# The rotated queries of the next tile handled by halves, one per step, and the last two expert blocks issued in another order

### What does this kernel compute?

```python
# cross attention of layer 0: 2 x 1024 queries, 16 heads, 64 rope columns each
q_c = q @ W_dq
q_rope = _rope((q_c @ W_qr).reshape(b, lq, H, R).transpose(0, 2, 1, 3), lq)
...
scores = (einsum('bhqd,bkhd->bhqk', q_nope, k_nope) + einsum('bhqr,bkr->bhqk', q_rope, k_rope)) * scale
scores = where(good[:, None], scores, NEG)          # a band of 9 keys by segment id
out = einsum('bhqk,bkhd->bqhd', softmax(scores), v).reshape(b, lq, H * HD) @ W_o
...
# mixture of experts of layer 0: 16 experts of width 352, the best 6 of each token
for e in range(E):
    y = y + cw[:, e:e + 1] * (silu(h @ w_gate[e].T) * (h @ w_up[e].T) @ w_down[e].T)
```

### What was edited?

Each of the sum, the rounding and the low half of the next tile's rope is done in two calls of eight heads. The two sums and roundings stand in steps 1 and 2 (they stood together in step 2), the two low halves in steps 2 and 3. TensorE turns the first eight heads of the next tile in step 3 right after the head products; it did so after the turn of the probabilities and the value product. VectorE's waits are for the half concerned. At the end of the experts TensorE does the down product of block 108 before the up products of block 110, and the turn of block 109 between them; the lists of the other engines for the experts stay as they were.

```diff
@@ SyncE
-            sp.wait_ge(rope_h, NT)
-            sp.wait_ge(rope_l, NT)
+            sp.wait_ge(rope_h, 2 * NT)
+            sp.wait_ge(rope_l, 2 * NT)
@@ TensorE
             def rope_turn(t, a):
-                pe.wait_ge(rope_l, t + 1)
+                pe.wait_ge(rope_l, 2 * t + a + 1)
...
                     heads_pe(t + 1, g)
                     if g < 2:
                         rope_pe(t + 1, g)
+                    if g == 3:
+                        rope_turn(t + 1, 0)
                 if row_tile(m, 2) is not None:
                     token_rows(row_tile(m, 2))
...
                     values(m - 3)
                 if m in RANK_AT:
                     ranks(RANK_AT[m])
-                if g == 3 and t + 1 < NT:
-                    rope_turn(t + 1, 0)
                 if m >= 4:
                     outputs(m - 4)
...
-            for b in range(NBLK):
-                if b + 1 < NBLK:
-                    expert_up(b + 1, slots[b + 1])
-                if b + 2 < NBLK:
-                    slots[b + 2] = slot_of(b + 2)
-                    turn_rows(b + 2)
+            for b in range(NBLK - 2):
+                expert_up(b + 1, slots[b + 1])
+                slots[b + 2] = slot_of(b + 2)
+                turn_rows(b + 2)
                 turn_hidden(b)
                 if b > 0:
                     expert_down(b - 1, slots.pop(b - 1))
-            expert_down(NBLK - 1, slots.pop(NBLK - 1))
+            expert_down(NBLK - 3, slots[NBLK - 3])
+            turn_hidden(NBLK - 2)
+            expert_up(NBLK - 1, slots[NBLK - 1])
+            expert_down(NBLK - 2, slots[NBLK - 2])
+            turn_hidden(NBLK - 1)
+            expert_down(NBLK - 1, slots[NBLK - 1])
@@ ScalarE
-            def rope_act(t):
-                act.wait_ge(rope_sum, t + 1)
+            def rope_act(t, a):
+                hs = slice(8 * a, 8 * a + 8)
+                act.wait_ge(rope_sum, 2 * t + a + 1)
                 if t > 0:
-                    act.wait_ge(tr_mm, tr_at["turn", t - 1, 1] + 1)
-                act.activation(rhl[:, :, 0, :], rot, ACT.Copy).then_inc(rope_h, 1)
+                    act.wait_ge(tr_mm, tr_at["turn", t - 1, a] + 1)
+                act.activation(rhl[:, hs, 0, :], rot[:, hs, :], ACT.Copy).then_inc(rope_h, 1)
...
-                    if g == 2:
-                        rope_act(t + 1)
+                    if g in (1, 2):
+                        rope_act(t + 1, g - 1)
                     if g == 3:
                         rope_copy(t + 1, 0)
@@ VectorE
             def rope_dve(t, a):
-                need(dve, rope_h, t)
-                need(dve, rope_l, t)
+                if t > 0:
+                    dve.wait_ge(rope_h, 2 * t + a - 1)
+                    dve.wait_ge(rope_l, 2 * t + a - 1)
@@ GpSimd
-            def rope_sum_pool(t):
-                pool.wait_ge(q_free, q_at["rope", t, 1] + 1)
-                pool.tensor_tensor(rot, rt1, rt2, ALU.add).then_inc(rope_sum, 1)
-
-            def rope_low_pool(t):
-                pool.wait_ge(rope_h, t + 1)
-                pool.tensor_tensor(rhl[:, :, 1, :], rot, rhl[:, :, 0, :], ALU.subtract).then_inc(rope_l, 1)
+            def rope_sum_pool(t, a):
+                hs = slice(8 * a, 8 * a + 8)
+                pool.wait_ge(q_free, q_at["rope", t, a] + 1)
+                pool.tensor_tensor(rot[:, hs, :], rt1[:, hs, :], rt2[:, hs, :], ALU.add).then_inc(rope_sum, 1)
+
+            def rope_low_pool(t, a):
+                hs = slice(8 * a, 8 * a + 8)
+                pool.wait_ge(rope_h, 2 * t + a + 1)
+                pool.tensor_tensor(rhl[:, hs, 1, :], rot[:, hs, :], rhl[:, hs, 0, :], ALU.subtract).then_inc(rope_l, 1)
...
-                if t + 1 < NT and g == 2:
-                    rope_sum_pool(t + 1)
-                    rope_low_pool(t + 1)
+                if t + 1 < NT:
+                    if g in (1, 2):
+                        rope_sum_pool(t + 1, g - 1)
+                    if g in (2, 3):
+                        rope_low_pool(t + 1, g - 2)
                 for k in range(3):
                     if m - 4 - k in SCORES_AT and BATCHES[SCORES_AT[m - 4 - k]][1] == 2:
                         place_batch(SCORES_AT[m - 4 - k], 4 * k, 4 * k + 4)
```

More of the change, by code:

```diff
@@ L1294, in _ @@
                 heads_act(0, g)
-            rope_act(0)
+            rope_act(0, 0)
+            rope_act(0, 1)
             rope_copy(0, 0)
@@ L2120, in place_batch @@
                     place(a + i // TOPE, i % TOPE)
-            rope_sum_pool(0)
-            rope_low_pool(0)
+            for a in range(2):
+                rope_sum_pool(0, a)
+            for a in range(2):
+                rope_low_pool(0, a)
             for m in range(STEPS):
```

### What did one profiled run look like?

How to read it: one execution, slowest core, us unless ns; L and a number is a source line. 1 busy time by engine, 2 the same in 40 slices (tenths; PEclk the granted TensorE clock), 3 DMA queues, 4 the chain that set the end, 5 groups by cost and what they waited for, 6 DMA issues and landing times.

```text
span 2077.2 us, 39689 instructions
## 1 busy us (share of the span) xinstructions
PE 1834.4 (88%) x13029; PEld 1085.9 (52%) x13029; DVE 1225.5 (59%) x2650; ACT 875.3 (42%) x1774; POOL 809.9 (39%) x659
## 2 busy tenths in 40 slices
PE   2575999989889389999999999996569989999998
PEld 1334666656656156666666666664434434444443
DVE  7854787877776333343333333331785677777776
ACT  3435777777776134344444444442232222212211
POOL 3102336554565533443344334432101334544542
PEclk6697999999999789999999999998789999999999
DMA  5313558667675266666666665544200346565554
GB/s 196 111 61 106 174 172 176 186 160 186 155 173 133 55 176 167 143 148 169 141 158 144 149 167 113 97 90 69 97 35 4 114 143 199 166 209 198 192 183 162
DMA packets 149136, 294.82 MB, mean 142 GB/s; under 512 B 40432, under 2 KB 77936, under 8 KB 144688
## 3 DMA queue, kind: packets, MB, share of 16 engines
q1 hardware_dynamic: 97968, 157.48, 26.4%
q0 software_dynamic: 46368, 126.29, 24.8%
q10 hardware_dynamic: 4608, 8.52, 1.3%
HBM read 426.00 MB, written 78.33 MB: 243 GB/s over the span
## 4 chain that ended last, share of the span: by engine, by line
PE 68%; DVE 10%; issue 6%; POOL 6%; ACT 5%; DMA 4%; SPq 0%; POOLq 0%; ACTq 0%; DVEq 0%
PE bank L205 19%; PE bank L206 19%; PE bank L207 19%; POOL expert_tokens L2106 3%; PE bank L999 2%; DVE work_arena L1461 2%; PE bank L1026 2%; DVE work_arena L168 1%; DVE ln_st L155 1%; ACT xt_arena L1242 1%; POOL work_arena L2088 1%; DMA work_arena<-in_moe_w 1%; POOL xt_arena L2092 1%; DMA work_arena<-in_ctxT 1%; DMA x_sum<-x,work_arena 1%
## 5 line engine op out<-in xcount | busy, mean ns | idle before, releaser
L205 PE MATMUL bank<-work_arena,xt_arena 128*128 (+1 forms) x1285 | 417.1, 327 | 0.9 <-ACT xt_arena L1370 0.9
L206 PE MATMUL bank<-work_arena,xt_arena 128*128 (+1 forms) x1285 | 416.9, 326 | 0.0
L207 PE MATMUL bank<-work_arena,xt_arena 128*128 (+1 forms) x1285 | 416.8, 326 | 0.0
L2175 POOL DMA_INDIRECT x_sum<-x,work_arena x111 | 175.5, 1581 | 400.0 <-ACT x L1389 201.9
L205 PE MATMUL bank<-work_arena 128*128 128x512 f16 (+1 forms) x680 | 261.8, 387 | 47.6 <-DVE work_arena L1461 18.8
L1934 DVE TENSOR_TENSOR xt_arena<-xt_arena,bank 128x352 f32<-128x352 f32 x111 | 57.8, 521 | 371.2 <-PE bank L207 371.2
L206 PE MATMUL bank<-work_arena 128*128 128x512 f16 (+1 forms) x680 | 261.7, 387 | 0.0
L207 PE MATMUL bank<-work_arena 128*128 128x512 f16 (+1 forms) x680 | 260.1, 384 | 0.0
L205 PE MATMUL bank<-xt_arena,work_arena 128*128 128x512 f16 (+1 forms) x560 | 212.7, 380 | 1.0 <-DVE xt_arena L174 1.0
L206 PE MATMUL bank<-xt_arena,work_arena 128*128 128x512 f16 (+1 forms) x560 | 212.5, 379 | 0.0
L207 PE MATMUL bank<-xt_arena,work_arena 128*128 128x512 f16 (+1 forms) x560 | 212.4, 379 | 0.0
(11 more groups left out here) (255 smaller groups left out, 3793.4 us busy)
## 6 DMA issues: line engine op xcount, KB each, us to landing
work_arena<-expert_w SPq DMA_DIRECT2D x111, 1408.0 KB
work_arena<-expert_w SPq DMA_DIRECT2D x111, 768.0 KB
work_arena<-in_moe_w SPq DMA_DIRECT2D x64, 352.0 KB
expert_w<-work_arena SPq DMA_DIRECT2D x86, 176.0 KB
work_arena<-in_moe_w SPq DMA_DIRECT2D x48, 256.0 KB
work_arena<-in_mlp_w SPq DMA_DIRECT2D x8, 1536.0 KB, 9.6
work_arena<-in_head_w SPq DMA_DIRECT2D x16, 512.0 KB, 3.6
expert_w<-work_arena SPq DMA_DIRECT2D x64, 128.0 KB
```

Of the source, the lines that this page charges most:

```text
L205: pe.matmul(o, a_hi, b_hi, start=start, stop=False)
L206: pe.matmul(o, a_hi, b_lo, start=False, stop=False)
L207: return pe.matmul(o, a_lo, b_hi, start=False, stop=stop)
L2175: pool.indirect_dma_start(out=xacc[:, :], out_offset=bass.IndirectOffsetOnAxis(ap=rid[:, i:i + 1], axis=0), in_=ysb[:, b % YB, :], in_offs ...
```

### How long did it take before?

| what | value |
|---|---|
| time, median of 3 (lowest to highest) | 2100.8 us (2089.52 to 2101.47) |
| the profiled execution's own time; span of its trace | 2079.02 us; 2077.2 us |
| TensorE busy (share of the span) | 1834.4 us (88%) |
| VectorE; ScalarE; GpSimd busy | 1225.5; 875.3; 809.9 us |
| attention, 215 to 650 us: TensorE busy | 400.15 of 435.00 us, granted clock 0.98 |
| in the same stretch VectorE; ScalarE; GpSimd busy | 341.03; 328.11; 216.67 us |
| 380 to 410 us: TensorE busy, granted clock | 28.26 of 30.00 us, 1.00 |
| 410 to 440 us: TensorE busy, granted clock | 25.78 of 30.00 us, 0.89 |

### What happened to the run time?

Run time stayed within half a per cent, down by 0.26%.

The kernel with the change takes 2092.3 us (2085.67 to 2098.63, 20 runs) against 2099.32 us (2089.52 to 2106.79, 20 runs): a ratio of 0.9974, 95% interval 0.9964 to 0.9985, which is 5.5 us less (0.0026 x 2099.3). It is faster, but by about a third of the forecast gain of 15.8 us, and its time lies inside the range that was given.

A forecast was written before the change was run, and what follows sets the result against it. The prediction took TensorE's waits for the next tile's rope as the attention limit, at most about 35 us. Attention 17 us less, experts 1 us more: 2100.8 - 17 + 1 = about 2085 us, range 2067 to 2100.

The forecast's parts named there:

- two waits of 20.7 and 13.5 us: Attention: TensorE's turn of eight heads waits 20.7 us for GpSimd's low half; the scores wait 13.5 us for ScalarE's copy.
- the 35 us in which TensorE idles: Attention steps: TensorE busy 400.15 of 435.00 us, so at most about 35 us to gain.
- GpSimd's path to the turn becomes shorter: Next tile's rope: after GpSimd's list writes only a half sum and a half low remain, 2.3 in place of 5.6 us.
- 2.1 us sooner at the turn is 2.1 us sooner at the end of the step, in seven tiles, 15 us: Every second tile, where GpSimd is late: net gain about 2.1 us each, 7 x 2.1 = 15 us.
- the turn's earlier place gives the copy more room, part of 4 us: Attention: the earlier turn gives ScalarE's copy more room; with some clock coming back, perhaps 4 us gained.
- the mechanism that the prediction named for the other side: Half sum delays normalizing; TensorE, stopped at the turn, loses over 1 us in 14 tiles: about 2112 us; slower by over 1%: 0.05.
- clock comes back: Attention: some TensorE clock returns (0.89 between 410 and 440 us); with more room for the copy, perhaps 4 us gained.
- the other tiles give some 4 us: Attention, the other seven tiles: their small waits go, 4 us or so gained.
- some 6 us return as other waits: Attention: part of the gain returns as waits on VectorE, ScalarE or the weight pieces, put at 6 us.
- the experts lose 1 us: End of experts: block 108's scaling, behind block 110's rounding on ScalarE, moves from 1433.40 to about 1434.5: 1 us lost.

### Why was the prediction wrong?

The forecast was 2085 us, 15.8 us less than before; the change brought 5.5 us (ratio 0.9974).

The main cause of the shortfall: the change moved the turn of the next tile's first eight heads ahead of the turn of the probabilities and of the value product in TensorE's list. Before, TensorE did that work and then waited for GpSimd's low half; now it waits first and does the work afterwards. In the last step of the five tiles in which GpSimd comes late from its list writes, the turn came 1.7 us sooner (5.98 us into the step on average in place of 7.66), and from the turn to the next scores it took 1.7 us longer (6.57 us in place of 4.90). The step stayed at 12.55 us against 12.57, and TensorE's wait at the turn in these tiles did not shrink: 16.8 us in total, 14.7 before. With the turn moved ahead and nothing else, the kernel became 20 us slower (2118.08 against 2097.87 us).

A second limit stands behind the first: ScalarE's copy of the turned heads, which the next scores need and which is last in ScalarE's list of the step. With the halves and the turn at its old place, the wait at the turn in the five tiles shrank to 3.2 us, but the scores, which had not waited for the copy there before, now waited 8.3 us for it; the kernel took 2088.33 us against 2097.87, ratio 0.9955. With the copy moved ahead in ScalarE's list as well, its wait over all tiles fell from 20.4 to 2.2 us and the kernel took 2079.32 us against 2096.57, ratio 0.993 (0.9905 to 0.9955), 14.7 us less than before and clear of the change's 0.9964 to 0.9985.

Point by point:

- **That two waits of 20.7 and 13.5 us make up nearly all of the 35 us in which TensorE idles**: not quite. The waits were read from 190 to 690 us and the 35 us from 215 to 650; about 6 us of the waits lie in the first tile, ahead of 215 us. And the two are not one chain: none of the 13.5 us for the copy lies in the five late tiles.
- **That GpSimd's path to the turn becomes shorter** (2.3 in place of 5.6 us): right. In tile 11 of the 16, which was followed in both traces, it is 2.4 in place of 5.6 us from the end of normalizing to the turn, and the turn came 1.6 us sooner in its step; 2.1 was forecast.
- **That 2.1 us sooner at the turn is 2.1 us sooner at the end of the step, in seven tiles, 15 us**: this step failed. First, only five tiles have list writes ahead of a next tile's turn; the sixth pair of tiles has its lists written when no next tile is left to turn. Second, in those five step 3, the last of a tile, took 12.55 us and had taken 12.57 (13.32 in another trace of the same attention code): at most 4 us of the 15. The turn was sooner, and what TensorE now does behind it took the gain away.
- **That the turn's earlier place gives the copy more room, part of 4 us**: wrong in sign. ScalarE's copy needs not only the turn but all that stands ahead of it in ScalarE's list, and two of those entries need the turn of the probabilities and the value product, which TensorE now makes after the turn. With whole sums the early turn costs 20 us, as said. With the halves it costs about 4 us by the ratios (0.9974 with it, 0.9955 without), which is not clear of noise, as the intervals overlap. This was the mechanism that the prediction named for the other side, and it took back part of the gain rather than all of it.
- **That clock comes back**: not in the change. In tile 11 TensorE idled 3.35 us in one piece at the turn, and the next products of 512 columns came every 0.43 us, at the lower of the clock's two levels of 1.2 and 2.4 GHz, and later every 0.22 us, at the upper. Over the whole step the granted clock was 0.86 before, 0.74 after, and 1.00 with the halves and the turn at its old place, where the wait at the turn was 0.98 us; there it fell in the next step instead (0.82, 9.29 us in place of 7.66), after 2.16 us of waiting for the copy. The Trainium skill's page "TensorE: Matmul & The Clock Gate" (Part 1: The HAM clock gate) says that TensorE's clock has these two levels and that recent activity decides between them; the trace agrees, with 0.43 and 0.22 us for the same product.
- **That the other tiles give some 4 us**: about half. Step 3 of the nine others went from 8.67 to 8.44 us, 2 us in all: their waits at the turn, 0.4 us each, mostly went, but the scores still stood 1.1 to 1.6 us for the copy. The first tile gave 1.3 us there (12.29 to 10.98) and 1.1 us in the step after, which had not been counted.
- **That some 6 us return as other waits**: no run prices this term by itself.
- **That the experts lose 1 us**: right in the mechanism, a little less in size. The new order puts the scaling of block 108 behind the rounding of block 110 on ScalarE; the distance from one serial add to the next went from 5.85 to 6.86 us, and 0.7 us of it is left at the last add. With that order alone the kernel took a ratio of 1.0005 (0.999 to 1.002).

The parts named here add up to 5 x 0.02 + 9 x 0.23 + 1.3 + 1.1 - 1.0 = about 3.6 us, within the 3.1 to 7.6 us of the measured interval. That is no full account: step 1 of tile 13 alone took 7.0 us longer in the trace after (14.21 against 7.21 us). From the first scores of step 0 to those of step 62 it was 488.6 us after, 484.6 us before, and 491.8 us in the second trace of the attention code of before, so one trace of each cannot add up a gain of 5.5 us.

Open: how much of the five steps' length is the half sum ahead of the list writes. With the last four of each batch's twelve list writes moved behind the low half, the wait at the turn fell from 19.6 to 2.8 us in total, but the kernel as a whole was no faster (0.9996): the scores waited 11.1 us for the copy in the five tiles, and other steps became longer. Nor was the copy moved ahead without the halves, or with the turn at its early place, so how much of the 14.7 us needs the halves is not shown.

### What carries over to other kernels?

Moving an instruction that may wait ahead of work that can run makes that work, and other engines' inputs with it, late; here it cost 20 us when done alone. Follow a wait through to what the next stage really waits for, and read the whole list of the engine that delivers it: once the turn came on time, its copy stood last in an in-order list, and the wait moved there. When a saving is multiplied by a number of places, list those places in the trace first.

### What did the runs show that was not expected?

TensorE also stops inside runs of products that wait for no engine in the profile. In step 1 of tile 13 of the changed kernel ("issue" is time in which the engine waited for nothing that the profile shows):

```profile
598.05 0.27 PE L858 MATMUL bank<-work_arena 128*128 128x128 f16 x1 [2.18 <-issue]
600.16 0.27 PE L859 MATMUL bank<-work_arena 128*128 128x128 f16 x1 [1.84 <-issue]
600.88 0.27 PE L860 MATMUL bank<-work_arena 128*128 128x128 f16 x1 [0.46 <-issue]
```

That step took 14.21 us. In the other three kernels with halves it took 14.15, 14.36 and 12.50 us; in those with whole sums 7.21 (the kernel before), 9.13 (only the experts' new order) and 10.33 us (only the early turn). One profile of each is too little to say that halves bring it, but up to 7 us of the gain may lie there. The larger of the two queues of instructions moved 116 packets, 1.90 MB in all, 16.4 KB each, and one of them falls between 593 and 603 us, when the packets of the busiest data queue took 91.3% of the DMA engines' time. The Trainium skill's page "Runtime: NRT & Kernel Launch" (Instruction fetch mechanics) says that an engine's instructions are refilled in blocks of 16 KiB by a DMA queue of its own; the packet size agrees. That a late block stopped TensorE here is a guess that no run tested, and one row speaks against it as the whole cause: in the kernel before, one such packet falls between 598 and 608 us, with the data queue at 102.7%, and step 1 of tile 13 took its 7.21 us without a stop.
